# Squares of queries and keys moved from ScalarE to GpSimd in a fused tokenizer and transformer block

## The edit

ACT no longer squares. POOL multiplies each raw unit in SBUF by itself, once the raw value is written. In a full iteration it squares units 0 to 3 ahead of its last difference (which still waits for `x2`), and units 4 to 7 behind that difference and ahead of the split of the queries. In the first iteration it squares all eight units in a row; in the second DVE still does.

```diff
@@ gpsimd
+            def square(g, u):
+
+                raw = unit_place(u, qT, kT)
+                pool.wait_ge(raw_ready, g * 8 + u + 1)
+                if u >= 4:
+                    pool.wait_ge(n2_done, g * 2 + 1)
+                pool.tensor_tensor(sq[:, u % 4, :], raw, raw, ALU.mult).then_inc(sq_ready, 1)
+
...
                     if score and out_:
                         if s == G - 1:
+                            for u in range(4 if 2 in now else 0):
+                                square(it + 2, u)
                             pool.wait_ge(x2_ready, (it + 1) * NR)
                         difference(it + 1, s)
                     if out_:
                         for n in SCALE_AT.get(s, ()):
                             scale_values(it, n)
+                for u in range(4 if score else 0, 8) if 2 in now and (out_ or not score) else ():
+                    square(it + 2, u)
                 for u in range(4 if 2 in now else 0):
                     q_heads(it + 2, u)
@@ scalar, qk_raw
-                if u >= 4:
-                    act.wait_ge(n2_done, g * 2 + 1)
-                act.activation(sq[:, u % 4, :], bank(b, HALF), ACT.Square, bias=w.q_bias[:, f:f + 1]
-                               ).then_inc(sq_ready, 1)
                 act.activation(unit_place(u, qT, kT), bank(b, HALF), ACT.Identity, bias=w.q_bias[:, f:f + 1]
                                ).then_inc(raw_ready, 1)
```

## The computation

```python
h = jnp.concatenate([h, txt], axis=1)                      # 64 x 82 x 256
h = h + attn(_layernorm(h))
h = h + ffn(_layernorm(h))                                 # silu(gate) * up, then down

def attn(x):                                               # 16 heads of 16
    q, k, v = jnp.split(x @ w_qkv.T + b_qkv, 3, axis=-1)
    q = _l2norm(to_heads(q))                               # t / max(sqrt(sum(t * t)), 1e-12)
    k = _l2norm(to_heads(k))
    cos = jnp.einsum('bhsd,bhtd->bhst', q, k)
    g_dist = jnp.arccos(jnp.clip(cos, -1.0 + EPS, 1.0 - EPS))
    attn_score = (1.0 + g_dist) ** (-3.2)
    n_c = jnp.sum(attn_score, axis=-2)
    k_tilde = attn_score / (n_r[..., :, None] * n_c[..., None, :])
    probs = k_tilde / jnp.maximum(jnp.sum(k_tilde, axis=-1, keepdims=True), 1e-12)
    return (probs @ v) @ w_out.T + b_out
```

## Where the time went without the edit

| | |
|---|---|
| time, median of 3 (lowest to highest) | 914.84 us (913.61 to 917.5) |
| the profiled execution's own time | 922.37 us |
| its span | 920.6 us |
| mean granted TensorE clock | 0.928 |
| PE busy | 766.9 us (83%) |
| ACT busy | 655.3 us (71%) |
| DVE busy | 637.9 us (69%) |
| POOL busy | 460.3 us (50%) |
| chain that ended last | PE 41%, DVE 28%, ACT 9%, issue 5%, POOL 1% |

### Profiler output for the unedited kernel

How to read it: one execution, slowest core, us unless ns; L and a number is a source line. 1 busy time by engine, 2 the same in 40 slices (tenths; PEclk the granted TensorE clock), 3 DMA queues, 4 the chain that set the end, 5 groups by cost and what they waited for, 6 DMA issues and landing times.

```text
span 920.6 us, 17946 instructions
## 1 busy us (share of the span) xinstructions
PE 766.9 (83%) x7244; PEld 646.1 (70%) x7244; DVE 637.9 (69%) x1319; ACT 655.3 (71%) x713; POOL 460.3 (50%) x413
## 2 busy tenths in 40 slices
PE   4989647665889888998898889888988898799798
PEld 4944325453768776877687778777877787688687
DVE  3886627787866786678668865876588648856762
ACT  4423115899688968896889788968897898798220
POOL 1435202508755665567555755575557542844131
PEclk9999557595999999999999999999999999988999
DMA  9920023010020002000200020102000100000000
GB/s 272 318 92 1 6 89 126 1 34 1 2 70 1 31 1 70 1 28 5 70 1 31 2 69 1 32 1 70 1 31 5 32 1 31 19 18 16 15 2 30
DMA packets 26883, 37.43 MB, mean 41 GB/s; under 512 B 2256, under 2 KB 25056, under 8 KB 26672
## 3 DMA queue, kind: packets, MB, share of 16 engines
q1 hardware_dynamic: 25296, 31.76, 11.1%
q0 software_dynamic: 1504, 4.52, 1.6%
HBM read 30.57 MB, written 10.75 MB: 45 GB/s over the span
## 4 chain that ended last, share of the span: by engine, by line
PE 41%; DVE 28%; ACT 9%; issue 5%; POOL 1%; DVEq 1%; DMA 0%; SPq 0%; ACTq 0%; POOLq 0%
PE ps L1716 12%; PE ps L1736 9%; DVE key_mass L1461 7%; DVE scores L1405 6%; PE ps L1779 5%; PE ps L1626 4%; DVE stats L1342 3%; PE ps L1676 2%; PE ps L1649 2%; ACT scores L1216 2%; ACT scores L1219 2%; PE ps L1749 2%; PE ps L1759 2%; ACT oT L1228 1%; PE ps L1689 1%
## 5 line engine op out<-in xcount | busy, mean ns | idle before, releaser
L1077 POOL TENSOR_TENSOR scores<-ln_one_plus_cos,scores 82x1312 f32<-82x1312 f32 x60 | 179.1, 2990 | 79.0 <-ACT scores L1184 42.3
L1716 PE MATMUL ps<-x2T,w_gate_up 128*128 128x328 f32 x384 | 93.5, 325 | 17.1 <-DVE oT L1442 11.7
L1461 DVE TENSOR_REDUCE key_mass<-scores 82x16 f32<-82x1312 f32 x64 | 96.4, 1506 | 12.5 <-ACT scores L1237 12.5
L1442 DVE TENSOR_TENSOR oT<-ps,oT 128x328 f32<-128x328 f32 x96 | 47.5, 495 | 79.8 <-ACT oT L1228 79.8
L1405 DVE TENSOR_SCALAR scores<-ps 82x1312 f32<-82x1312 f32 x64 | 95.3, 1494 | 10.0 <-PE ps L1649 9.8
L1071 POOL TENSOR_TENSOR v_weighted<-v_weighted 82x256 f32<-82x256 f32 x64 | 39.2, 613 | 109.5 <-DVE v_weighted L1464 109.3
L1716 PE MATMUL ps<-x2T,w_gate_up_lo 128*128 128x328 f32 x384 | 89.7, 315 | 0.0
L1716 PE MATMUL ps<-x2T_lo,w_gate_up 128*128 128x328 f32 x384 | 89.3, 314 | 0.0
L1183 ACT ACTIVATE ln_one_plus_cos<-scores 82x1312 f32<-82x1312 f32 x64 | 82.4, 1287 | 7.9 <-DVE scores L1405 5.4
L1093 POOL CAST hidden_high<-oT 128x328 fp32r<-128x328 f32 x64 | 29.4, 459 | 110.4 <-DVE oT L1446 110.4
L1716 PEld LDWEIGHTS ps<-x2T,w_gate_up 128*128 128x128 f32 x384 | 63.5, 189 | 28.6 <-DVE oT L1442 13.5
(11 more groups left out here) (229 smaller groups left out, 2051.4 us busy)
## 6 DMA issues: line engine op xcount, KB each, us to landing
tokens<-in_txt SPq DMA_DIRECT2D x1, 4928.0 KB, 18.9
patches<-in_patches SPq DMA_DIRECT2D x6, 768.0 KB, 11.7
h_in<-tokens SPq DMA_DIRECT2D x16, 256.0 KB, 3.0
h_bias<-tokens SPq DMA_DIRECT2D x16, 256.0 KB, 3.4
out<-h SPq DMA_DIRECT2D x16, 256.0 KB
h_in<-tokens SPq DMA_DIRECT2D x16, 128.0 KB, 3.4
h_bias<-tokens SPq DMA_DIRECT2D x16, 128.0 KB, 3.5
out<-h SPq DMA_DIRECT2D x16, 72.0 KB
```

Of the source, the lines that this page charges most:

```text
L1077: pool.tensor_tensor(sc[0:S, s, :], lnp[0:S, s % 2, :], sc[0:S, s, :], ALU.subtract).then_inc(x_ready, 1 if g else 2)
L1461: dve.tensor_reduce(place, sc[0:S, s, :].rearrange("p (h q) -> p h q", q=S), AX.X, ALU.add).then_inc(mass_ready, 1)
L1716: last = pe.matmul(bank(b, HALF), w_[:, c, feats], x_[:, c, toks], start=(n == 0), stop=(n == len(terms) - 1))
```

## A guess before measuring

The prediction took PE's program order, with both head sums waiting for squares ahead of the MLP, as the bound. Six full iterations at 1.5 us (9 us) plus 0.7 us for the first gave 914.84 + 9.7 = 924.5 us, range 918 to 929.

## On the chip

Slower: a run takes 1.7% more time than it did.

| | before | changed |
|---|---|---|
| time, median | 916.17 us (4 runs) | 933.71 us (4 runs) |
| lowest to highest | 913.61 to 921.27 | 932.8 to 934.49 |
| ratio, 95% interval | | 1.0172, [1.0116, 1.0228] |
| span of the profiled execution | 920.6 us | 931.0 us |
| ACT busy | 655.3 us | 632.7 us |

The kernel became slower: the medians differ by 17.5 us, and the ratio of 1.0172 stands for 15.8 us; 9.7 us had been forecast. In a second measurement of the same two kernels the ratio was 1.0208, [1.0162, 1.0255].

What follows compares the result with a forecast made beforehand.

Steps and rivals of the forecast that it cites:

- what bounds the stage: Where the change acts, the end hangs on PE's program order: both head sums precede the MLP, each waiting for four squares.
- ACT's relief: ACT loses eight instructions of 0.53 us per iteration, but they hardly bound anything, as ACT sat idle between units.
- the first half: In full iterations, POOL's squares of units 0 to 3 end near 447.4 against 446.62; first head sums slip about 0.7 us.
- the length of the squares: Each POOL square, a multiply with two full operands, takes 0.75 to 0.85 us; the nearest row was 0.736 us.
- first step: In full iterations, POOL's last difference still starts at about 447.56, lasts 2.99 us and leaves POOL free at 450.55.
- the forecast of 1.5: Per full iteration, second head sums start near 453.7 instead of 452.15, about 1.5 us later, covering the earlier 0.7 us slip.
- the term of 6 x 1.5 = 9 us: Six full iterations each pass on the 1.5 us delay through the MLP, with nothing later absorbing it: 9 us.
- second step: In the first iteration, where POOL is free, squaring adds only about 0.7 us of latency.
- The forecast's rival: Earlier raw values remove PE's waits of 3.7 + 3.2 us and slack hides the second squares: 908 us; chance of faster 0.06.

## Afterwards

### Why the prediction was right in direction and wrong in size

The prediction forecast a slower kernel at 924.5 us (918 to 929), from 914.84 us. The changed kernel took 933.71 us beside 916.17 us, 1.0172 times as long, [1.0116, 1.0228]; a second measurement gave 1.0208, [1.0162, 1.0255].

**The main cause.** The MLP of one group stands in PE's program order behind the second sums of squares of another. Units 4 to 7 are squared by POOL behind its last 3 us difference, so those sums start 16.03 us behind the iteration's first transpose of `x1` (the input of the projection) instead of 13.77, and the MLP starts 2.26 us later. Nothing behind it takes that back: between two iterations with the clock at its upper level throughout, the first transposes of `x1` were 90.0 us apart before and 92.3 us changed (from the second full iteration on). Six full iterations make 13.6 us. The first iteration adds 6.4 us, 56.7 instead of 50.3 us between the first transposes of the two first groups. Together that is 20.0 us, 1.022 times the time before; the measured ratios have it inside their intervals, and the medians of the two measurements differ by 17.5 and 19.0 us. With both of the avoidable terms taken away at once (the first iteration squared by ACT, and units 2 and 3 of the others) the ratio fell to 1.0065, [1.0023, 1.0106], on a chip on which the kernel before had a median of 921.66 us and the changed kernel was not timed.

**Right: what bounds the stage, and that ACT's relief is worth nothing.** ACT lost 22.6 us of busy time (655.3 to 632.7) and no mark of the timeline came earlier by it. PE waited 28.5 us for POOL's squares.

**Right: the first half.** The prediction had the first head sums (PE's sums of the squares of units 0 to 3) slip by about 0.7 us; they slipped by 0.69 us (8.38 to 9.07).

**Nearly right: the length of the squares.** 0.75 to 0.85 us was taken from POOL's split of the queries at 0.736 us; undisturbed squares took 0.73 us, just below that, and four in a row 2.81 us.

**Wrong, first step: that the last difference would still start at the same place.** The prediction took its start from the trace before and let the squares of units 2 and 3 end just ahead of it. But those squares run beside DVE's normalisation of `x2`, whose end releases the difference, and made it 2.98 us long instead of 2.03. The difference started 0.95 us later (9.18 to 10.13), and the four squares and the head sums behind it too. With units 2 and 3 squared by ACT, the normalisation took 2.03 us, the difference started at 9.18 and the second sums at 15.08 to 15.10: 1.3 us late, close to the forecast of 1.5, and the first transposes of `x1` were 91.3 us apart. So the term of 6 x 1.5 = 9 us measures 7.9 us without the slowed normalisation and 13.6 us with it. In the kernel before, with two multiplies added at that moment whose result nobody reads, the normalisation took 2.87 us and the time stayed at 1.0003, [0.9971, 1.0036]: the slowed normalisation is not costly in itself, only through the squares that wait behind the difference.

**Wrong, second step: 0.7 us for the first iteration.** The prediction counted only a latency there, because "POOL is free"; but DVE is not. It splits the MLP's weights with instructions of 1.75 and 1.22 us. Squares of 0.73 us took up to 2.25 us beside them, DVE's instructions 2.29 and 1.75 us. The first head sums, right behind these squares, were 3.0 us late. The late squares then pushed POOL's split of the queries, and the first scores waited 2.59 us for it where they had waited for DVE's last keys. With ACT squaring in that iteration alone the stretch was 50.4 us; with POOL squaring in that iteration alone it was 56.9 us and the ratio 1.0044, [1.0008, 1.0081]. The forecast missed 5.7 us here. How the 6.4 us divide between the slowed squares, their place in the chain and the lower clock that stood in parts of the stretch was not taken apart.

**The other side.** The forecast's rival had 908 us, by raw values that come earlier and take 6.9 us of PE's waits away. Nothing of it appeared in the time. Of those waits 3.6 us stayed; the other 3.2 us, ahead of the transposes of `x2`, gave way to longer waits of the head sums just before.

**Why the instructions slow each other.** The rows of the changed kernel show pairs that take turns: in the first iteration DVE's instruction of 1.75 us took 2.29 us when POOL's square had begun 0.4 us ahead of it, and the next square, 0.73 us alone, took 2.25 us and ended 0.6 us behind DVE's. The Trainium skill, "SBUF — State Buffer", section "SBUF: two separate sides", says that VectorE and GpSimd share one pair of SBUF ports as an exclusive lock: where VectorE's operation runs in a mode that uses two ports, or has two SBUF inputs while GpSimd's reads SBUF, the one that starts first has the pair for its whole instruction and the other waits. By that rule a square of 0.73 us would wait for the rest of the long instruction and then run, which is what these rows show. The unread multiplies, which had no data in common with DVE, fit it as well: the normalisation took 2.87 us beside them. Which port each instruction took is not in the records, so the lock as the reason is argued; the slowing itself is measured.

**What stays open.** Taking away one term alone did not lower the time as its stage promised. With ACT squaring units 2 and 3 the stage was 0.95 us shorter in each of six iterations, 5.6 us in all, and the medians, timed side by side, differed by 1.7 us (935.96 and 934.29). With all eight squares ahead of the difference the second sums came 0.8 us earlier in four of six iterations, and the ratio was 1.0197. The shorter stages do reach the end where the clock does not fall: the iterations then take 91.3 and 91.5 us instead of 92.3. Falls of the granted clock to 0.5 for some 3 us each hide it. One that fell ahead of the MLP made it 0.5 to 1.2 us later, and that happened in four of six iterations of one profile with ACT squaring units 2 and 3 and in two of six of another. At like mean clocks that kernel and the changed one, timed side by side, were 3 to 6 us apart, 4.9 us by a straight line through their 12 executions (an estimate). Whether a shorter stage itself makes the clock fall more often was not settled: iterations with the very same program had 2, 3 and 6 falls between 240 and 800 us in three profiles.

### What to carry to other kernels

Before moving work to an engine with idle time, look at the place in its program order, not at the idle sum: POOL was idle half of the span, but four squares behind a 3 us instruction came 2.3 us late for a PE that runs in order. Then ask what runs on the neighbour at that moment and whom the neighbour releases; the start of an instruction in the trace before is only valid as long as nothing new slows its releaser. And cost the odd iterations by their own rows, since the first one here cost almost three times as much as a full one (6.4 against 2.26 us).

### What the runs showed of the hardware

- VectorE and GpSimd slowed each other, also without shared data. A normalisation of six instructions went from 2.03 to 2.87 us beside two multiplies of a constant; a square of 0.73 us took 2.25 us beside a two-input instruction of 1.75 us.
- Short falls of TensorE's clock go with the scatter. Within one kernel, an execution at a mean granted clock of 0.924 took 942.4 us and one at 0.941 took 932.1 us. The rows show such a fall to 0.5, the lower of the two levels (1.2 of 2.4 GHz), from 367.8 to 371.2 us, in the kernel with ACT squaring units 2 and 3, right behind 2 us in which PE waited for squares; the sums and transposes there took 1.32 and 2.57 us instead of 0.76 and 1.53.
